# Wide attention: the row of maxima by two transfers through DRAM in place of matmuls with the identity

### What does this kernel compute?

```python
scores = q @ k.T * scale            # 2048 x 2048 for each sequence and head
attn = softmax(scores, axis=-1)     # exp(scores - max of the row) / sum
out += (attn @ v) @ Wout_of_head
```

### What was edited?

In the wide stage (`ops.bounced` is set there alone) the items "turn" and "place" are no longer in the plan. VectorE copies the 128 x 4 tile of negated maxima into one of two `narrow` tiles. The sync engine stores that tile to one of two DRAM scratch rows of 512 numbers with the order changed to that of the queries, waits until the store has landed, and then fetches the scratch row twice, straight into rows 0 and 64 of the chunk's part of `QH`. The first score matmul of the chunk waits for both fetches. The relative and the causal attention keep the matmuls.

```diff
-            if due and due[now] and (projected or kind != "prep"):
+            if due and due[now] and (projected or kind != "prep") and not (bounced and kind == "turn"):
...
+        narrow = [m.sbuf(f"{tag}_narrow{k}", [P, QT], F32R, c_) for k in range(2)]
...
+        if ops.bounced:
+            @block.sync
+            def _(sp):
+                for i in items:
+                    if i.kind == "rows":
+                        scratch = ops.bounced[i.u % 2]
+                        sp.wait_ge(maxima_ready, i.u + 1)
+                        if i.u >= 2:
+                            sp.wait_ge(row_in, 32 * (i.u - 1))
+                        sp.dma_start(scratch.rearrange("(t p) -> p t", t=QT), narrow[i.u % 2][:].bitcast(F32),
+                                     allow_slow_non_contiguous=True).then_inc(bounce, 16)
+                        sp.wait_ge(bounce, 16 * (i.u + 1))
+                        for row in ops.rows(i):
+                            sp.dma_start(row.bitcast(F32), scratch.rearrange("(o n) -> o n", o=1)).then_inc(row_in, 16)
...
-                if i.kind in ("scores", "aux_scores") and i.first:
+                if i.kind in ("scores", "aux_scores") and i.first and ops.bounced:
+                    pe.wait_ge(row_in, 32 * (i.u + 1))
+                elif i.kind in ("scores", "aux_scores") and i.first:
                     slot_done(pe, turned[i.u])
...
+                    if ops.bounced:
+                        if i.u >= 2:
+                            dve.wait_ge(bounce, 16 * (i.u - 1))
+                        nc.vector.tensor_copy(narrow[i.u % 2][:], top[:]).then_inc(maxima_ready, 1)
+                        continue
...
-        ops.place = lambda i: QH[i.g % 2][0:ROWS_M, chunk(i)]
+        ops.bounced = [nc.dram_tensor(f"maxima{k}", [CHUNK], F32).ap() for k in range(2)]
+        ops.rows = lambda i: [QH[i.g % 2][row:row + 1, chunk(i)] for row in (0, D)]
```

More of the change, by code:

```diff
@@ L236, in __init__, with plan @@
         self.first = self.last = self.diagonal = self.corner = False
-def plan(heads, causal, relative, projected):
+def plan(heads, causal, relative, projected, bounced):
     LEAD, PREP, JOIN = 6, 2, 2
@@ L305, in plan @@
             i.n, scores = scores, scores + 2
-            assert ("place", i.u) in of
+            assert ("rows" if bounced else "place", i.u) in of
             masked += 2 if i.diagonal else 1 if i.corner else 0
@@ L314, in plan @@
         of[i.kind, i.u] = i
-    return items, [of["turn", u].n for u in range(heads * CHUNKS)]
+    return items, [] if bounced else [of["turn", u].n for u in range(heads * CHUNKS)]
 def attend(m, tag, heads, W, prepare, probs, dst, causal=False, relative=False):
@@ L330, in attend @@
         maxima = m.sbuf(tag + "_maxima", [P, QT * ROWS_M], F32R, c_)
+        narrow = [m.sbuf(f"{tag}_narrow{k}", [P, QT], F32R, c_) for k in range(2)]
         scaled = [m.sbuf(f"{tag}_scaled{k}", [P, QT * D], F32, c_) for k in range(2)]
         aside = [m.sbuf(f"{tag}_aside{k}", [P, 2 * P], F32, c_) for k in range(4)] if relative else None
-        names = ("score_ready slot_ready exp_done masked chosen out_ready outT_done maxima_ready row_step recip_step cleared "
+        names = ("score_ready slot_ready exp_done masked chosen out_ready outT_done maxima_ready row_step recip_step bounce row_in cleared "
                  "filled added").split()
-        (score_ready, slot_ready, exp_done, masked, chosen, out_ready, outT_done, maxima_ready, row_step, recip_step, cleared,
+        (score_ready, slot_ready, exp_done, masked, chosen, out_ready, outT_done, maxima_ready, row_step, recip_step, bounce, row_in, cleared,
          filled, added) = (m.sem(f"{tag}_{n}") for n in names)
@@ L338, in attend @@
         ops = prepare(m, tag, c_)
-        items, turned = plan(heads, causal, relative, ops.projected)
+        items, turned = plan(heads, causal, relative, ops.projected, ops.bounced)
         block = c_.enter_context(nc.Block())
@@ L538 @@
 class Operands:
-    projected, load, constants = False, None, ()
+    projected, load, constants, bounced = False, None, (), None
 def causal_constants(m, a, Y, R, Vall, QS, KS, C, mask, q_in, k_in):
```

### Where does the old version spend its time?

How to read it: one execution, slowest core, us unless ns; L and a number is a source line. 1 busy time by engine, 2 the same in 40 slices (tenths; PEclk the granted TensorE clock), 3 DMA queues, 4 the chain that set the end, 5 groups by cost and what they waited for, 6 DMA issues and landing times. The chain is left out here.

```text
span 2984.0 us, 44686 instructions
## 1 busy us (share of the span) xinstructions
PE 2553.8 (86%) x16776; PEld 1466.0 (49%) x16776; DVE 1854.2 (62%) x3645; ACT 1308.9 (44%) x2520; POOL 448.2 (15%) x1172
## 2 busy tenths in 40 slices
PE   5678898898988578875876999999999999999567
PEld 4345566666665334434444555555555555555343
DVE  3645555555553578865775666666666666666444
ACT  0213444444444146662332555555555555555434
POOL 0233333333333212221000000000000000000000
PEclk9999999999999579996995999999999999999779
DMA  0370331132300232200000000000000000000000
GB/s 30 124 155 6 51 51 24 28 51 51 51 1 1 47 45 33 33 1 26 1 1 9 1 1 1 1 1 1 1 1 1 1 1 1 1 1 1 1 18 13
DMA packets 25405, 64.64 MB, mean 22 GB/s; under 512 B 12905, under 2 KB 13868, under 8 KB 20044
## 3 DMA queue, kind: packets, MB, share of 16 engines
q1 hardware_dynamic: 25196, 61.79, 10.6%
HBM read 30.13 MB, written 9.44 MB: 13 GB/s over the span
## 5 line engine op out<-in xcount | busy, mean ns | idle before, releaser
L1132 DVE TENSOR_REDUCE wide_part<-psum 128x1 f32<-128x512 f32 x1024 | 656.9, 683 | 104.6 <-PE psum L1115 99.0
L432 ACT ACTIVATE wide_probs<-psum 128x512 f32<-128x512 f32 x1024 | 528.6, 604 | 399.1 <-PE psum L1127 373.5
L399 PE MATMUL psum<-wide_probs,X 128*64 128x512 f32 x2048 | 495.7, 605 | 0.0
L959 DVE TENSOR_REDUCE relative_part<-psum 128x1 f32<-128x512 f32 x360 | 233.0, 686 | 119.0 <-PE psum L931 61.0
L1115 PE MATMUL psum<-XH,wide_QH 64*128 64x512 f32 x1024 | 240.8, 463 | 28.8 <-DVE wide_part L1132 28.1
L399 PEld LDWEIGHTS psum<-wide_probs,X 128*64 128x64 f32 x2048 | 124.2, 136 | 230.0 <-issue 148.8
L530 POOL TENSOR_TENSOR H<-H,wide_scaled 128x256 f32<-128x256 f32 x64 | 47.0, 734 | 1181.5 <-DVE wide_scaled L471 1181.5
L1123 PE MATMUL psum<-wide_QH,XH 64*128 64x512 f32 x512 | 201.4, 393 | 0.0
L1122 PE MATMUL psum<-wide_QH,XH 64*128 64x512 f32 x512 | 201.4, 393 | 0.0
L1126 PE MATMUL psum<-wide_QH,XL 64*128 64x512 f32 x512 | 200.7, 392 | 0.0
L1127 PE MATMUL psum<-wide_QH,XL 64*128 64x512 f32 x512 | 200.5, 392 | 0.0
(11 more groups left out here) (308 smaller groups left out, 5157.3 us busy)
## 6 DMA issues: line engine op xcount, KB each, us to landing
rel_L<-turned SPq DMA_DIRECT2D x32, 512.0 KB, 12.1
turned<-rconst_staged SPq DMA_DIRECT2D x32, 256.0 KB, 2.4
rel_Q<-rel_R SPq DMA_DIRECT2D x48, 128.0 KB, 5.5
rel_K<-rel_R SPq DMA_DIRECT2D x48, 128.0 KB, 6.3
causal_Q<-turned SPq DMA_DIRECT2D x42, 128.0 KB, 5.3
causal_K<-turned SPq DMA_DIRECT2D x18, 128.0 KB, 6.3
ids<-tokens_dram SPq DMA_DIRECT2D x1, 2048.0 KB
rconst_turn<-rel_turn_dram SPq DMA_DIRECT2D x1, 2048.0 KB, 10.5
```

The costliest lines, as they stand in the source:

```text
L399: last = nc.tensor.matmul(m.bank(O_BANK)[g * W:(g + 1) * W, seen:], ops.values_of(i.g, i.y * GROUP + r), probs[(i.cycle * GROUP + r) % AHE ...
L432: nc.scalar.activation(probs[n % AHEAD][:, seen:], m.bank(S0 + n % SBANKS)[:, seen:], ACT.Exp).then_inc(exp_done, 1)
L959: return nc.vector.tensor_reduce(out, bank, axis=AX.X, op=ALU.max)
L1132: ops.maximum = lambda i, r, bank, out: nc.vector.tensor_reduce(out, bank, axis=AX.X, op=ALU.max)
```

### How long did it take before?

| what | value |
|---|---|
| time, median of 3 runs (lowest to highest) | 2989.07 us (2987.51 to 2994.81) |
| the profiled execution's own time | 2985.76 us |
| its span | 2984.0 us |
| TensorE busy over the span | 2553.8 us (86%) |
| VectorE busy | 1854.2 us (62%) |
| ScalarE busy | 1308.9 us (44%) |
| GpSimd busy | 448.2 us (15%) |
| wide turn, first to last matmul | 1623.6 to 2773.3 us |
| TensorE's granted clock from 1690 to 2600 us | 1.00 of full speed |

### Did it help?

Run time went up by 2.0%.

| | before | after |
|---|---|---|
| time, median (lowest to highest) | 2988.29 us (2987.27 to 2994.81, 4 runs) | 3047.94 us (3045.87 to 3057.95, 4 runs) |
| span of the profiled execution | 2984.0 us | 3044.1 us |

The ratio is 1.0203, with a 95% interval of 1.0185 to 1.0221: the change costs about 60 us.

The account below looks back on a forecast made before the run. TensorE was taken to bound the wide attention stage; removing the turn's matmuls saves 0.40 us in each of 64 chunks, about 26 us, with the added chain of 6 to 8.5 us hidden: 2989 less 26 is 2963 us, range 2953 to 2990.

Parts of the forecast that it names:

- What the removed matmuls are worth: TensorE, wide attention stage: dropping the turn's four matmuls saves 0.40 us per chunk, about 26 us over 64 chunks.
- VectorE's share is worth nothing: VectorE is busy only 2.66 to 3.35 us of a cycle, so losing the turn's addition there gains nothing.
- the idle time in the projection cycle stays: TensorE's 0.28 us idle in the 5.12 us cycle projecting new queries hangs on unchanged copy and maxima, so stays.
- The lead of 11.4 us: Time from the maxima's copy to the chunk's first score matmul: 11.8 us, 11.4 without the turn; the chain must fit.
- I estimate 3 to 5 us for the store: Sync engine's store of 512 single numbers to DRAM: 3 to 5 us, within a chain of 6 to 8.5 us.
- The prediction's strongest way to slower: The store's 512 pieces take 11 us, the row comes 2.0 us late per chunk: about 3091 us; slower 0.22.
- 2 to 2.5 for the fetches, and 1 for issue and wake-up: Rest of the sync engine's chain: two fetches of 2 KB rows, 2 to 2.5 us, plus 1 us issue and wake-up.

### Why was the prediction wrong?

The prediction was 2963 us, 26 us faster; the kernel took 3047.94 us, 60 us slower. The main cause is that the row of maxima reaches the query operand on average about 1.3 us after TensorE is ready for it, in each of the 64 chunks: 86.1 us of waiting at the first score matmul, against a forecast saving of 26 us. The row is late because its store, which writes single numbers side by side into 2 KB of DRAM, kept the sync engine waiting 9.2 us and not 3 to 5. With the pieces begun one cycle earlier, so that the row had time to arrive, the kernel with the same transfers took 2967.33 us and waited 0.5 us for the row. That 86.1 less 26 is just the 60 us lost is partly luck: TensorE's wait at the pieces fell by 16.7 us, and its busy time fell by 6.4 us and not by 26.

- **What the removed matmuls are worth: nearly right.** The prediction read 0.40 us a chunk from two cycles of TensorE, 4.32 us with the turn and 3.92 us without, and made 26 us of it. The cycle is 3.92 us after the change, and the kernels in which next to nothing waits for the row, with a cycle more of lead, with the pieces 512 bytes apart or with the store in plain order, are 21 to 24 us faster than the kernel before (2967.33, 2965.28 and 2964.56 against 2988.34 us). The 2 to 5 us that are missing from 26 are not explained by these runs.
- **That VectorE's share is worth nothing: right.** No gain beyond that sum showed.
- **That the idle time in the projection cycle stays: missed, in the harmless direction.** TensorE's wait at the pieces fell from 28.8 to 12.1 us in the changed kernel; with the store in plain order or its pieces spread it stayed, at 29.3 us.
- **The lead of 11.4 us, from the copy of the maxima to the score matmul that needs them: right.** In the chunk read after the change TensorE was ready 11.6 us after the maxima's copy.
- **"I estimate 3 to 5 us for the store": the step that failed.** The store kept the sync engine waiting 9.2 us on average. The estimate went by small transfers that landed in 1.9 and 5.4 us. But both are fetches from DRAM, and neither is a store of single numbers into one short stretch of it. The number of pieces, which the estimate worried about, costs little: 512 of them, 512 bytes apart, kept the sync engine waiting 1.5 us. Side by side they took six times as long, and half as many side by side still 7.9 us. The prediction's strongest way to slower was this store, at 11 us and with a total of 3091 us. It had the right place and a chain of 13.4 us where 12.8 was measured, but it put the delay down to the number of pieces, and slower had a chance of only 0.22.
- **"2 to 2.5 for the fetches, and 1 for issue and wake-up": too short, without deciding the outcome.** From the first fetch's issue to the matmul it was 3.85 us in the chunk read, against 3 to 3.5 expected. With a store of 5 us the row would still have been in time: 5 and 3.85 are under 11.6.

The Trainium skill (DMA: Bandwidth & Descriptors, Rules for kernel authors) says that a strided last dimension becomes one descriptor per element. The trace agrees: the store shows 528 packets for 512 numbers. The same page (Specifications) says that a transfer below 512 bytes is done by reading, modifying and writing. The runs bear on that only in part: with pieces of 4 bytes that lie 512 bytes apart the sync engine waited only 1.5 us, and with pieces of 4 bytes side by side 9.2 us. Such rewriting, one after another where pieces share a stretch, would fit both, but no run here shows it at work.

What stays open is which neighbourhood counts. Pieces of 16 bytes, 32 of them in the same 512 bytes, were not slow at all (a wait of 1.3 us), so sharing 512 bytes is not enough by itself; it may be a smaller stretch, or pieces that different transfer engines write at the same time. No run separates these.

### What carries over to other kernels?

A transfer that is to replace work on the critical path has to be set against its lead, as a chain: issue, landing, second issue, second landing. When the two are within a few microseconds, the margin is the question, and here each microsecond beyond it costs 64. A store that scatters single numbers into a small stretch of DRAM should not be priced from other small transfers: store what lies together in one partition as one piece, spread the pieces out, or give the chain more lead. Each of these alone took TensorE's wait for the row away here. But only the longer lead did so with the right row: the plain order brings the numbers back in another order, and with the pieces spread out the fetches still read 2 KB side by side, so what it would cost to fetch the scattered numbers was not measured.

### What did the runs show of the hardware?

- A store of 512 pieces of 4 bytes that fill 2 KB kept the engine that waited for it 9.2 us on average; one of as many pieces 512 bytes apart kept it 1.5 us, and landed 1.8 us after its issue. The packets of the slow store are all on record within 0.4 us, so the profile's share of busy transfer engines shows none of the remaining 7.6 us; only the wait of the engine that issued the next transfer does.
- After its wait the first score matmul took 0.50 us in the chunk read, where it took 0.39 us before; over the stage the mean of that line rose from 393 ns before to 410 ns.
- After five of the waits for the row, of 1.4 to 2.3 us, TensorE's granted clock fell from 1.00 to 0.50 of full speed for about 3 us. In the kernels with more lead and with the pieces spread out, where next to nothing waits for the row, it read 1.00 in windows of 100 us from 1760 to 2760 us.
